# Selective scan and 2:4 sparse FFN block: inputs laid out ahead of the launch, batch 0's taps on VectorE, batch 2's compares on VectorE

### What does this kernel compute?

```python
# 4 batches, L = 256, 256 channels, 16 states, 4 taps, hidden 1024
def xattn(ctx, z, in_w, conv_w, conv_b, x_proj_w, dt_w, dt_b, A_log, D):
    x = einsum('ed,bld->bel', in_w, ctx)
    u = silu(depthwise_causal_conv(x, conv_w) + conv_b)
    dt_lo, Bm, Cm = split(einsum('ke,bel->bkl', x_proj_w, u), (8, 16, 16))
    delta = softplus(einsum('er,brl->bel', dt_w, dt_lo) + dt_b)
    A = -exp(A_log)
    # for each t: state = state * exp(delta_t * A) + delta_t * u_t * B_t ;  y_t = sum_n state * C_t
    return (y + D * u) * silu(z)

def ffn(x, w_gate, w_up, w_down):
    h = silu(x @ w_gate) * (x @ w_up)
    return keep_2_largest_abs_of_each_4(h) @ w_down

x = x + tanh(g_xattn) * xattn(ctx_1024, layernorm(x), ...)
x = x + tanh(g_ffn) * ffn(layernorm(x), ...)
```

### Which lines change?

The host transposes and permutes the weights and the context ahead of the launch (context as channels by time, gate and up columns in the order of the FFN's groups, all small vectors in one array), so that the kernel's transposes, copies and strided reads of them go. For batch 0 the projection is one matmul per half of the channels and the four taps are added after it, the first by ScalarE and three by VectorE; other batches keep the tap matmuls, whose scaled weights GpSimd now makes. Batch 0's softplus is done half by half, and ScalarE's table load follows the copy of the B and C rows. The copy of batch 0's rows is cut (0,1), (1,4), (4,8); x of batch 1 and the context and x of batches 2 and 3 load behind it. Drives are made one unit ahead or two, by the place in a group of eight. Batch 2's compares move to VectorE. The warm-up matmuls are 26 where they were 40, and all slots in the table are new.

```diff
-WARM = 40
-BC_PARTS = [((0, 2), (2, 4), (4, 8)), ((0, 8),), ((0, 8),), ((0, 8),)]
+SIGNED = 2
+AHEAD = ((1,), (1,), (1,), (1,), (1, 2), (2,), (), (1,))
+WARM = 26
+BC_PARTS = [((0, 1), (1, 4), (4, 8)), ((0, 8),), ((0, 8),), ((0, 8),)]
...
-    ("silu", 2): dict(A=61.45), ("up", 2, 3): dict(T=60.87, V=63.85), ("compare", 2, 0): dict(A=62.45, G=63.2),
+    ("silu", 2): dict(A=66.15), ("up", 2, 3): dict(T=62.12, V=64.61), ("compare", 2, 0): dict(A=70, V=64.4),
...
-    ("compare", 2, 1): dict(A=63.5, G=64.6), ("residual", 3): dict(T=63.35, V=64.65, G=67.9),
+    ("compare", 2, 1): dict(A=76.25, V=66.35), ("residual", 3): dict(T=66.62, V=70.15, G=77.2),
...
@@ sync
+            sp.dma_start(in_wt[:], in_w).then_inc(in_loaded, 16)
+            sp.dma_start(ctx_t[:, 0, TAPS - 1:], ctx_in[0]).then_inc(ctx_loaded[0], 16)
...
                 if step[0] == "weights":
+                    sp.dma_start(x_sb[:, 1], x[1].rearrange("(c p) d -> p c d", p=P)).then_inc(x_loaded[1], 16)
...
+                    for later in range(2, B):
+                        sp.dma_start(ctx_t[:, later, TAPS - 1:], ctx_in[later]).then_inc(ctx_loaded[later], 16)
+                        sp.dma_start(x_sb[:, later], x[later].rearrange("(c p) d -> p c d", p=P)).then_inc(x_loaded[later], 16)
@@ gpsimd
+                elif kind == "taps":
+                    pool.wait_ge(taps_loaded, 16)
+                    pool.wait_ge(in_loaded, 16)
+                    for k in range(TAPS):
+                        pool.tensor_tensor(in_taps[:, k], in_wt[:], tap_rows[:, k], ALU.mult).then_inc(taps_ready, 1)
@@ scalar
-                elif kind == "context":
-                    bank = has(act, step)
...
-                    act.activation(ctx_t[:, b % 2, TAPS - 1:], bank[:].rearrange("p a t -> p (a t)")[:, 0:L],
-                                   ACT.Copy).then_inc(ctx_turned, 1)
+                elif kind == "conv":
+                    act.wait_ge(small_loaded, 16)
+                    for c in range(C):
+                        bank = has(act, ("conv", 0, c))
+                        act.activation(u[:, 0, c], bank[:, 0], ACT.Identity, bias=conv_b_sb[:, c:c + 1],
+                                       scale=conv_w_sb[:, c, TAPS - 1:TAPS]).then_inc(tapped[c][0], 1)
@@ vector
+                elif kind == "conv":
+                    halves = [has(dve, ("conv", 0, c)) for c in range(C)]
+                    for k in range(1, TAPS):
+                        for c in range(C):
+                            dve.wait_ge(tapped[c][k - 1], 1)
+                            dve.scalar_tensor_tensor(u[:, 0, c, k:], halves[c][:, 0, 0:L - k], conv_w_sb[:, c, TAPS - 1 - k:TAPS - k],
+                                                     u[:, 0, c, k:], ALU.mult, ALU.add).then_inc(tapped[c][k], 1)
...
+                elif kind == "softplus" and b == 0:
+                    for c in range(C):
+                        bank = has(dve, ("step", 0, c))
...
+                        dve.tensor_tensor(delta[:, c], sp_abs[:, c], sp_ln[:, c], ALU.add).then_inc(delta_ready, 1)
...
+                        dve.tensor_tensor(du[:, c], delta[:, c], u[:, 0, c], ALU.mult).then_inc(du_ready, 1)
...
                 elif kind == "unit":
                     n = index(*step[1:])
-                    if n + 2 < UNITS * B:
-                        drive_of(n + 2)
+                    for ahead in AHEAD[n % NH] if n > 1 else ((), (0, 1))[n]:
+                        if n + ahead < UNITS * B:
+                            drive_of(n + ahead)
...
-                        last = dve.scalar_tensor_tensor(h_kept[:, c, j], bank[:, m], 0.0 if b < B - 1 else 1.5 - j, h[:, c, j],
+                        last = dve.scalar_tensor_tensor(h_kept[:, c, j], bank[:, m], 0.0 if b < SIGNED else 1.5 - j, h[:, c, j],
@@ tensor
-                elif kind == "context":
-                    pe.wait_ge(ctx_loaded[b], 16)
...
+                elif kind == "conv" and b == 0:
+                    pe.wait_ge(in_loaded, 16)
+                    pe.wait_ge(ctx_loaded[0], 16)
+                    for c in range(C):
+                        bank = take(("conv", 0, c))
+                        pe.matmul(bank[:, 0], in_wt[:, c * P:(c + 1) * P], ctx_t[:, 0, TAPS - 1:], start=True,
+                                  stop=True).then_inc(filled[BANK["conv", 0, c][0]], 1)
```

More of the change, by code:

```diff
@@ L56 @@
[L56 to L65, removed]
@@ L71 @@
[L71 to L75, removed]
@@ L81 @@
[L81 to L85, removed]
@@ L91 @@
[L91 to L95, removed]
@@ new lines @@
+    ("shift", 2): dict(V=15.5), ("gate_in", 2): dict(A=10.6), ("x_dbl", 2): dict(T=12.5, V=14, A=16.8),
+    ("bc", 2): dict(S=26.1), ("step", 2): dict(T=18.45), ("softplus", 2): dict(A=21.15, V=26.8, G=24.25),
+    ("delta", 2): dict(G=26.1), ("dup_delta", 2): dict(S=28.7), ("context", 3): dict(V=29.65, G=34.85),
+    ("conv", 3, 0): dict(T=24.75), ("conv", 3, 1): dict(T=28.65), ("conv", 3, 2): dict(T=34.2), ("conv", 3, 3): dict(T=35.5),
+    ("shift", 3): dict(V=39.75), ("gate_in", 3): dict(A=34.7), ("x_dbl", 3): dict(T=35.8, V=37.3, A=35.9),
@@ new lines @@
+    ("bc", 3): dict(S=33.55), ("step", 3): dict(T=38.15), ("softplus", 3): dict(A=37.05, V=41.4, G=40.75),
+    ("delta", 3): dict(G=40.9), ("dup_delta", 3): dict(S=52.05), ("finish", 0, 0): dict(V=11.15, G=13.05),
+    ("finish", 0, 1): dict(V=17.65, G=16.55), ("residual", 0): dict(T=18.9, V=19.5, G=18.7),
+    ("norm", 0): dict(V=20.5, A=21.5), ("normed", 0): dict(T=22.75, A=24, V=25.25), ("gate", 0, 1): dict(T=26.25, A=25.45),
+    ("up", 0, 0): dict(T=27.05, V=31.35), ("gate", 0, 2): dict(T=26.35, A=27.8), ("gate", 0, 0): dict(T=25.45, A=24.05),
@@ new lines @@
+    ("wins", 0, 1, 0): dict(T=37.3, V=37.4), ("down", 0, 1, 1): dict(T=40.5), ("finish", 1, 0): dict(V=28.6, G=30.25),
+    ("norm", 1): dict(V=40.1, A=38.15), ("residual", 1): dict(T=37.1, V=37.2, G=35.5),
+    ("finish", 1, 1): dict(V=33.85, G=32.4), ("normed", 1): dict(T=40.25, A=39.25, V=41.4),
+    ("gate", 1, 0): dict(T=40.6, A=40.3), ("gate", 1, 1): dict(T=40.7, A=42.55), ("gate", 1, 2): dict(T=42.25, A=42.85),
+    ("gate", 1, 3): dict(T=42.8, A=43.5), ("silu", 1): dict(A=44.9), ("compare", 1, 0): dict(A=45.25, G=47.3),
@@ new lines @@
+    ("finish", 2, 0): dict(V=44.7, G=44.75), ("finish", 2, 1): dict(V=49.55, G=47.6),
+    ("residual", 2): dict(T=51.7, V=53.2, G=53.85), ("norm", 2): dict(V=54.25, A=53.7),
+    ("normed", 2): dict(T=55.65, A=55.95, V=56.3), ("gate", 2, 0): dict(T=58.35, A=57.35),
+    ("gate", 2, 1): dict(T=58.4, A=58.95), ("gate", 2, 2): dict(T=58.6, A=59.5), ("gate", 2, 3): dict(T=58.75, A=60.65),
+    ("up", 2, 0): dict(T=58.8, V=62.8), ("up", 2, 1): dict(T=58.9, V=63.3), ("up", 2, 2): dict(T=60, V=63.75),
@@ L111, in order @@
 def order():
[L114 to L119, removed]
+    steps = [((T, A), ("load",)), ((G, V), ("masks",)), ((T, A, V), ("conv", 0)), ((A,), ("gate_in", 0)), ((T, A, V), ("x_dbl", 0)),
+             ((S,), ("bc", 0)), ((T,), ("step", 0)), ((A, V), ("softplus", 0)), ((A,), ("tables",)), ((G,), ("taps",)),
+             *(((T,), (kind, 0, 0)) for kind in ("spread_delta", "spread")), ((T,), ("spread_delta", 0, 1)),
+             ((S,), ("weights",)), ((A,), ("masks",)), ((A, V), ("ahead",))]
     placed = [(float(n), 0, ALL, ("unit", n // UNITS, n % UNITS)) for n in range(B * UNITS)]
@@ L134, in banks @@
             continue
-        if kind == "x_dbl" and s[1] == 0:
-            keys, bank = [s], 1
+        if s in (("conv", 0), ("step", 0)):
+            places = [((kind, 0, 0), 2), ((kind, 0, 1), 0 if kind == "conv" else WORK + 4)]
+        elif s == ("x_dbl", 0):
+            places = [(s, 1)]
         elif kind == "spread_delta":
-            keys, bank = [s], s[2]
+            places = [(s, s[2])]
         elif kind == "spread":
-            keys, bank = [s], WORK
-        elif kind in ("context", "x_dbl", "step") or (kind == "conv" and s[2] == 0):
-            keys, bank = [s[:2] if kind == "conv" else s], 2
-        elif kind == "project":
-            keys, bank = [("project", i) for i in range(2)], 0
+            places = [(s, WORK)]
+        elif kind in ("x_dbl", "step") or (kind == "conv" and s[2] == 0):
+            places = [(s[:2], 2)]
@@ L145, in banks @@
         elif kind in ("residual", "normed"):
-            keys, bank = [s], 0
+            places = [(s, 0)]
         elif kind in ("gate", "up"):
-            keys, bank = [s], s[2] % 2 + (2 if kind == "up" and s[1] == B - 1 else 0)
+            places = [(s, s[2] % 2 + (2 if kind == "up" and s[1] == B - 1 else 0))]
         elif kind == "wins":
-            keys, bank = [s], s[3]
-        elif kind == "taps":
-            keys, bank = [("taps", 0)], 0
-        elif kind == "down" and s[1] >= B - 1 and s[3] == 0:
-            keys, bank = [s[:3]], 4 + s[2]
+            places = [(s, s[3])]
+        elif kind == "down" and s[1] == B - 1 and s[3] == 0:
+            places = [(s[:3], 4 + s[2])]
@@ L155, in banks @@
```

(115 more changed lines are left out.)

250 lines of the change are left out of this document (105 added, 145 removed).

### What does the profiler show before the change?

The page is one execution under the profiler, slowest core; times in us unless marked ns, Lnnn a source line. Parts: engine busy times, 40 slices in busy tenths (PEclk is TensorE's granted clock), DMA queues, the critical chain, the costliest instruction groups (busy, mean ns, idle before and its releaser), DMA issues.

```text
span 234.2 us, 3352 instructions
## 1 busy us (share of the span) xinstructions
PE 186.6 (80%) x1126; PEld 135.3 (58%) x1126; DVE 176.2 (75%) x285; ACT 138.1 (59%) x250; POOL 135.5 (58%) x122
## 2 busy tenths in 40 slices
PE   8672686483851699999849999869899994799995
PEld 7541373132431367767526688645679863599984
DVE  0316689989999996599998988899999745603572
ACT  1153439989495475796992868986475862511310
POOL 2000029689698983799993797699774679100000
PEclk9796779955895557999988999997999997999999
DMA  5715994398008900400007914000001000001001
GB/s 143 203 52 129 232 370 168 90 208 158 0 7 178 183 0 0 90 3 1 0 0 157 207 54 87 0 0 0 4 0 46 3 0 0 0 3 45 3 0 45
DMA packets 10146, 16.79 MB, mean 72 GB/s; under 512 B 2666, under 2 KB 7698, under 8 KB 9362
## 3 DMA queue, kind: packets, MB, share of 16 engines
q1 hardware_dynamic: 8482, 16.57, 28.7%
q10 hardware_dynamic: 1648, 0.02, 0.4%
HBM read 13.83 MB, written 1.18 MB: 64 GB/s over the span
## 4 chain that ended last, share of the span: by engine, by line
PE 29%; POOL 26%; issue 17%; DVE 12%; DMA 8%; ACT 5%; SPq 2%; POOLq 0%; DVEq 0%; ACTq 0%
POOL prod L431 15%; POOL leads L448 8%; PE work L924 7%; DVE state L705 6%; DMA bc_all<-bc_rows_dram 5%; PE y_ps L811 4%; PE work L859 3%; PE work L951 3%; PE decay L951 3%; PE work L938 3%; DMA h<-in_L_xattn_conv_w_dram 2%; DVE drive L622 2%; PE du_ps L885 2%; ACT decay L475 1%; ACT beats L608 1%
## 5 line engine op out<-in xcount | busy, mean ns | idle before, releaser
L431 POOL TENSOR_TENSOR prod<-state,bc_all 128x512 f32<-128x512 f32 x64 | 82.6, 1306 | 48.5 <-DVE state L705 45.9
L705 DVE TENSOR_TENSOR_SCAN state<-decay,drive 128x512 f32<-128x512 f32 x64 | 77.6, 1214 | 2.4 <-issue 1.9
L622 DVE TENSOR_TENSOR drive<-du_ps,bc_all 128x512 f32<-128x512 f32 x64 | 43.2, 678 | 6.1 <-PE du_ps L885 5.1
L475 ACT ACTIVATE decay<-delta_d,a_neg 128x255 f32<-128x255 f32 x96 | 40.7, 465 | 7.9 <-DVE state L705 7.3
L811 PE MATMUL y_ps<-prod,gather 128*64 128x256 f32 x256 | 41.8, 433 | 2.5 <-POOL prod L431 2.5
L924 PE MATMUL work<-xnt_lo,up_hi 128*128 128x256 f32 x120 | 36.9, 307 | 0.7 <-DVE h L761 0.7
L924 PE MATMUL work<-xnt_hi,up_lo 128*128 128x256 f32 x120 | 34.4, 287 | 0.0
L924 PE MATMUL work<-xnt_hi,up_hi 128*128 128x256 f32 x120 | 34.3, 286 | 0.0
L924 PEld LDWEIGHTS work<-xnt_lo,up_hi 128*128 128x128 f32 x120 | 23.4, 195 | 6.8 <-issue 4.6
L811 PEld LDWEIGHTS y_ps<-prod,gather 128*64 128x64 f32 x256 | 17.6, 150 | 16.5 <-POOL prod L431 5.9
L448 POOL TENSOR_TENSOR leads<-up_raw 128x768 f32<-128x768 f32 (+2 forms) x18 | 22.5, 1277 | 2.8 <-ACT up_raw L600 2.3
(11 more groups left out here) (106 smaller groups left out, 270.4 us busy)
## 6 DMA issues: line engine op xcount, KB each, us to landing
bc_all<-bc_rows_dram SPq DMA_DIRECT2D x6, 1024.0 KB, 9.7
delta_d<-sp_abs SPq DMA_DIRECT2D x12, 128.0 KB, 2.8
x_sb<-in_x_dram SPq DMA_DIRECT2D x4, 256.0 KB, 7.3
bc_all<-bc_rows_dram SPq DMA_DIRECT2D x4, 256.0 KB, 5.6
bc_all<-bc_rows_dram SPq DMA_DIRECT2D x2, 512.0 KB, 9.9
up_raw<-in_L_ffn_w_gate_dram SPq DMA_DIRECT2D x1, 1024.0 KB, 13.0
up_raw<-in_L_ffn_w_up_dram SPq DMA_DIRECT2D x1, 1024.0 KB, 14.5
down_sb<-in_L_ffn_w_down_dram SPq DMA_DIRECT2D x1, 1024.0 KB, 16.5
```

What stands on the lines that cost most here:

```text
L431: pool.tensor_tensor(prod[:, n % N_PROD], state[:, n % N_STATE], bc_all[:, b % 2, 1, step[2] % NH][:, None].broadcast_to([P, 2, L]), ALU.m ...
L475: last = act.activation(decay[n % N_DECAY][:, r, 1:L], steps[:, 1:L], ACT.Exp, scale=a_neg[:, 2 * c + r, np:np + 1])
L622: dve.tensor_tensor(drive[:, n % N_DRIVE], du_ps[:], bc_all[:, b % 2, 0, np][:, None].broadcast_to([P, 2, L]), ALU.mult).then_inc(drive_re ...
L705: dve.tensor_tensor_scan(state[:, n % N_STATE].rearrange("p a t -> p (a t)"), decay[n % N_DECAY][:].rearrange("p a t -> p (a t)"), drive[: ...
```

### What were the times without the change?

| | before |
|---|---|
| median of 3 runs | 234.87 us |
| profiled execution: time / span | 236.04 / 234.2 us |
| mean granted TensorE clock | 0.876 |
| busy PE / DVE / ACT / POOL | 186.6 / 176.2 / 138.1 / 135.5 us |
| 64 scans on VectorE, mean | 77.6 us, 1214 ns |
| 64 products on GpSimd, mean | 82.6 us, 1306 ns |
| GpSimd subtractions of the compares, 18 | 22.5 us |
| DMA moved | 16.79 MB |

### What happened to the run time?

The kernel now needs 6.3% less time.

The changed kernel takes 220.22 us (median of 4 runs, 219.60 to 221.87) where the kernel before takes 235.49 us (4 runs beside it): the ratio is 0.937, 95% interval 0.928 to 0.946, that is 15.3 us less. The profiled execution took 221.87 us, with a span of 220.1 us, so it is the slowest of the four; its spans are compared with the span of 234.2 us of before.

What follows compares the result with a forecast made beforehand. The scan chain, with 64 scans nearly back to back on VectorE, was taken to set the kernel's middle. Start 5.5 us and tail 4.5 us off 234.9 us, middle nothing, gave 225 us, range 219 to 231.5.

Steps and rivals of the forecast that it cites:

- Start, forecast 5.5 us: Before the first scans: batch 0's projections replace the tap convolution, end near 9 us, 4.6 us earlier; all following moves too.
- The new place of the drives: At the first units: drive 4 no longer stands before the scan of unit 2, worth 1 us or so.
- No loads of x beside the rows' copy: At the start: the B and C rows' copy also moves earlier, with no later batches' x loads beside it; no separate size.
- The table load takes part of that back: At the start: ScalarE's table load, now behind the row copy, takes back part of the start's gain; no size given.
- The middle gives nothing: Along the 64 scans: no gain, as VectorE, the fullest engine there, only gains work.
- Tail, forecast 4.5 us: After the last scan: batch 2's compares on VectorE bring counts 6 us sooner; the last norm's chain leaves 4.5 us.
- the step from counts to time: In the tail: counts 6 us sooner become 4.5 us of time, as the last layer norm's chain limits TensorE.
- The way to the other side: First to last scans: transfer-bound copy, moved loads and VectorE fuller by 4 us delay scans; 241 us, slower 0.06.

### Why the time was right and the account of it only in part

**The main cause.** The scans start earlier and hand that on. The ninth of the 64 scans stands at 36.59 us where it stood at 45.27 us, 8.7 us earlier, and the last one is 12.2 us earlier, of a profiled span that is 14.1 us shorter. With the tap matmuls alone put back for batch 0 the ninth scan moved by 5.6 us and the time by 5.5 us (225.75 against 220.22 us). How large this is hangs on TensorE's clock: these tap matmuls took 6.45 us, most of it at the lower level, and 3.90 us in another kernel that had them at the upper level; before they took 5.40 us. The second cause is the new order of the steps together with the rule by which drives are made: with the slots of before the changed kernel took 227.33 us, and with drives always two units ahead, as before, 228.34 us.

**Start, forecast 5.5 us: right in kind, too small.** The forecast let the projections begin near 5 us, put 0.7 us for them, 0.45 for ScalarE's pass and 0.44 for each of six on VectorE, and ended at about 9 us, 4.6 us earlier than before. Measured: the projections ran from 3.73 to 5.75 us (2.0 us), the six passes took 2.58 us, the end came at 8.44 us, 5.1 us earlier. The 0.7 us set 2 matmuls against 16 that are passes; each matmul has two passes, so it was 4 against 16, or 1.35 us, and the rest is the clock (last section). The early beginning and the long projections are errors that cancel. What was missed lies behind the taps: the copy of the B and C rows on ScalarE starts 6.1 us earlier (9.71 against 15.79 us), the first drive 7.7 us (17.97 against 25.68 us), the first scan 8.8 us (18.70 against 27.49 us). So 1.0 us came between taps and rows, where VectorE no longer copies transposed weights ahead of the next projection, 1.6 us from there to the first drive, with the softplus now done half by half, and 1.1 us as the first scan stands behind one drive and not three. The halving was given no time of its own; with it undone the ninth scan was 1.9 to 2.4 us late and the kernel took 224.53 us. The new place of the drives was put at "1 us or so"; with the old rule the ninth scan was 2.9 us late, in part as the rows' copy is cut otherwise now. These single costs (5.6, 1.9 to 2.4, 2.9) add to more than the 8.7 us, so they overlap.

**No loads of x beside the rows' copy: no cause.** With the loads put back ahead of the copy, and the copy cut as before, the kernel took 220.47 us, 0.3 us more. The copy came earlier since its rows did: they left ScalarE at 10.1 us, where it was 16.2 us.

**The table load takes part of that back: it took nothing that shows.** It ran from 10.10 to 11.38 us, while TensorE made the step product, and the first Abs began at 11.43 us. The Trainium skill, "ScalarE activation tables: per-element evaluation and per-set limits", section "What a function is on this engine", has two functions in different sets one table load of 1283 ns apart; the trace has 1.28 us, and it agrees.

**The middle gives nothing: this step failed.** It gave 3.5 us between the ninth and the last scan. The argument was that VectorE is the fullest engine and only gains work. But from the ninth to the 33rd scan it had been busy for 55.4 us of 62.2, and afterwards for 55.3 of 58.1: idle time went, not work. Of the idle time of before 3.2 us were waits for the sum over states and 1.9 us stood ahead of one scan; only 0.5 us was a wait of a drive. That the order of the steps sets this was seen with the old slots in the changed kernel: the same stretch took 62.0 us again, and from the ninth to the last scan it was 141.2 us, with 137.8 us in the changed kernel and 141.3 us before. The rule for drives does not make the gain by itself, but the order needs it: with drives always two units ahead the ninth to the last scan took 142.1 us, as one refill of the tile that the drives read held VectorE for 3.46 us, and the new order on the kernel before, with the old rule, took 146.7 us. The forecast named the new order only as a risk, and the rule only for the first units.

**Tail, forecast 4.5 us: too large.** From the end of the last scan to the end of the span 46.4 us became 44.5 us, 1.9 us less. In four of five other profiled kernels with the same slots of the tail it was 43.0 to 43.3 us, 3.1 to 3.4 us less than before, as only 3.2 us and not 4.4 us passed from the last matmul to the end. The compares alone, moved to VectorE in the kernel before, gave 234.15 us against 234.93 us, 0.8 us, which is not resolved. What failed is the step from counts to time: 5.3 us of GpSimd and ScalarE were taken off the chain, but in TensorE's order the counts stand behind the residual's transposes, and the last norm's transposes came only 1.3 us earlier. The rest of the tail's gain comes from the new slots: with the tail's slots alone put back the changed kernel took 224.06 us, with slots and compares 226.32 us.

**The sum.** 10 us were forecast and 15.3 came, inside the range of 219 to 231.5 us. Start and middle gave 12.2 us where 5.5 were forecast, the tail 1.9 where 4.5 were: two errors that partly cancel, so that the time fell into the range is in part luck. The way to the other side, that the weights' transfers and a fuller VectorE delay the last scans, did not come about: its busy time rose by 2.3 us only.

### What carries over to other kernels?

Where one engine runs the recurrence and also prepares its operands, price each prepared operand by what it waits for, at every place where its source tile is refilled, and not only by its duration: a prefetch put too far ahead in an in-order queue holds up the work that it was to feed. A full engine can still be made denser: look for its idle time and what ended it before saying that the middle gives nothing (6.8 us of 62.2 were idle here, 2.8 us of 58.1 afterwards). A saving ahead of a dense chain is handed on almost whole (5.5 us of time for 5.6 us of start), a saving beside a waiting chain is worth what the next wait leaves (0.8 us for two compares). A new order and the rule that goes with it should be tried apart and together: on the old code the new order lost 1.5%. And one profiled execution has its own clock and its own last store: effects of a microsecond are read against several.

### What was not expected of the hardware?

The two projections, of two passes each, took 2.0 us, from 3.73 to 5.75 us. Their passes start 0.43 us apart. That is the pace of the tap convolution of before where its granted clock was 0.50 (1.2 GHz), from 8.97 to 12.38 us; at 1.00 (2.4 GHz) its passes start 0.22 us apart. The profile gives 1.00 for the first microseconds of every run here, but its first record of the clock comes later, at 6.31 us in the changed kernel, and what stands before it is not measured. In the changed kernel with drives always two ahead the first record, of 1.00, comes at 3.77 us, and the same two projections took 1.10 us:

```profile
3.73 2.02 PE L828 MATMUL work<-ctx_t,in_wt 128*128 128x256 f32 x4
```

```profile
3.73 1.10 PE L829 MATMUL work<-ctx_t,in_wt 128*128 128x256 f32 x4
```

So the projections ran at the lower level of the clock. When the clock first rises differs between kernels whose first 5 us are the same: with 26 warm-up matmuls and these projections the first record came at 3.77, 4.83, 5.45, 5.57 and 6.31 us, and in two kernels (loads put back, tail's slots put back) only at 20.49 and 20.11 us, with the passes 0.42 us apart in the next projection too and the rows 0.9 us later at ScalarE. In three kernels with the 40 warm-up matmuls of before it came at 5.31 to 5.55 us. No run changed the number of warm-up matmuls alone, so what the 26 cost or gave is open.

And the time of one kernel is spread by more than some of the effects: the changed kernel's four spans were 217.8 to 220.1 us.
